# Weight rounding moved from VectorE to ScalarE and GpSimd, and maxima of the first attention merged in pairs

### What is the reference?

```python
# attention: softmax over 64 context rows per head
scores = jnp.einsum('bkgsd,bktd->bkgst', qh, kh) * scale
attn = jax.nn.softmax(scores, axis=-1)

# last stage
scale_w = jnp.maximum(jnp.max(jnp.abs(w)) / FP8_MAX, 1e-06)
w8 = (w / scale_w).astype(jnp.float8_e4m3fn)     # w_fc (1024 x 256), w_proj (256 x 1024)
h = jnp.square(jax.nn.relu(_fp8_matmul(x2d, w_fc)))
out = _fp8_matmul(h, w_proj)
x = x + jnp.tanh(g_ffn[1]) * out
```

### Which lines change?

The four maxima of a tile in the first attention become two, each over two PSUM banks. The scaling of the weights (value times inverse scale) goes to ScalarE, the floor stays on VectorE, and the sum and the difference go to GpSimd. All of that moves from steps 4 to 8 to steps 24 to 29 of the second attention (NT is 32). The two largest-magnitude reductions come a step later, TensorE's small transposes for them stand later in their step, ScalarE's loop over the steps of the second attention is unrolled, and the first rounding of the last stage's data waits for the four pieces.

```diff
+                        if NT - 6 <= t < NT - 2:
+                            rounded_weights(t - NT + 6)
+            def rounded_weights(n):                      # GpSimd
+                part = slice((n % 2) * 2 * CH, (n % 2 + 1) * 2 * CH)
+                pool.wait_ge(F["wsx"], n + 1)
+                pool.wait_ge(F["wc_done"], n + 1)
+                pool.tensor_tensor(UW8[n % 2], UW8[n % 2], CW8[n % 2], ALU.add).then_inc(F["wu_done"], 1)
+                pool.wait_ge(F["wu_done"], n + 1)
+                pool.tensor_tensor((WF8, WP8)[n // 2].rearrange("p k f -> p (k f)")[:, part], UW8[n % 2], CW8[n % 2], ALU.subtract).then_inc(F["w8_ready"], 1)
...
             def weight_magnitudes(n):                    # ScalarE
                 act.wait_ge(F["was"], 3)
                 if n >= 2:
                     act.wait_ge(F["w8_ready"], n - 1)
                 act.activation(CW8[n % 2], src, ACT.Abs, scale=FS[:, 18 + n // 2:19 + n // 2]).then_inc(F["wabs"], 1)
+                act.activation(UW8[n % 2], src, ACT.Copy, scale=FS[:, 12 + n // 2:13 + n // 2]).then_inc(F["wsx"], 1)
...
-                    if layer == 1 and known(t) and 4 <= t < 8:
-                        weight_magnitudes(t - 4)
-                sweep(act, step, LAST[layer], 12 if layer else 4)
+                    if layer == 1 and known(t) and NT - 8 <= t < NT - 4:
+                        weight_magnitudes(t - NT + 8)
+                if layer == 0:
+                    sweep(act, step, LAST[layer])
+                else:
+                    for t in range(-3, LAST[layer] + 1):
+                        step(t, t % NKD)
...
-            def weight_rounding(n):                      # VectorE: floor, sum, difference
+            def weight_floor(n):
+                dve.wait_ge(F["wabs"], n + 1)
+                dve.tensor_scalar(CW8[n % 2], CW8[n % 2], FLOOR, None, ALU.max).then_inc(F["wc_done"], 1)
...
-                    dve.wait_ge(a["mx_ready"], t * nmx + u + 1)
-                    dve.tensor_reduce(XG[q][...], bank[2 + r].rearrange("p (g n k t) -> p g n k t", n=n, k=2, t=S),
-                                      AX.X, ALU.max).then_inc(a["mx_done"], 1)
+                    elif r == 0:
+                        dve.wait_ge(a["mx_ready"], t * nmx + u + 2)
+                        dve.tensor_reduce(XG[q][...], bank8[:, 2 * 512:4 * 512].rearrange("p (r g n k t) -> p r g n k t", r=2, n=n, k=2, t=S),
+                                          AX.X, ALU.max).then_inc(a["mx_done"], 2)
...
-                        if -1 <= t < 1:
-                            weight_scales(t + 1)
+                        if 0 <= t < 2:
+                            weight_scales(t)
...
-                        if 5 <= t < 9:
-                            weight_rounding(t - 5)
+                        if NT - 7 <= t < NT - 3:
+                            weight_floor(t - NT + 7)
...
+                    dve.wait_ge(F["w8_ready"], 4)        # before the first rounding of the data
```

More of the change, by code:

```diff
@@ L469, in flamingo_block @@
     fnames = ("mxt", "mxr", "mxs", "tp_ready", "xf_ready", "am_done", "amx", "ams", "abs_ready", "c_done", "sx_ready", "u_done", "x8_ready",
-              "wam", "was", "wabs", "wc_done", "wu_done", "w8_ready", "hm_done",
+              "wam", "was", "wabs", "wsx", "wc_done", "wu_done", "w8_ready", "hm_done",
               "hr", "fs", "h_ready", "r_ready", "hs_ready", "hc_done", "hu_done", "h8_ready", "y_ready", "y_done")
@@ L1042, in weight_scales, with quantise @@
                     dve.tensor_scalar(FS[:, 18:20], FS[:, 12:14], GRID, None, ALU.mult).then_inc(F["was"], 1)
[L1044 to L1050, removed]
-            def weight_rounding(n):
[L1053 to L1058, removed]
+            def quantise(src, inv, cc, uu, n):
+                dve.wait_ge(F["abs_ready"], n + 1)
+                dve.tensor_scalar(cc, cc, FLOOR, None, ALU.max).then_inc(F["c_done"], 1)
+                dve.wait_ge(F["c_done"], n + 1)
+                dve.scalar_tensor_tensor(uu, src, inv, cc, ALU.mult, ALU.add).then_inc(F["u_done"], 1)
+            def weight_floor(n):
+                dve.wait_ge(F["wabs"], n + 1)
+                dve.tensor_scalar(CW8[n % 2], CW8[n % 2], FLOOR, None, ALU.max).then_inc(F["wc_done"], 1)
             def attention(layer, a):
@@ L1085, in maxima @@
                                               AX.X, ALU.max).then_inc(a["mx_done"], 2)
-                        return
-                    dve.wait_ge(a["mx_ready"], t * nmx + u + 1)
-                    dve.tensor_reduce(XG[q][:, gp * 2 * gpu:(gp + 1) * 2 * gpu, :].rearrange("p g (m w) -> p g m w", w=rp)[:, :, r * n:(r + 1) * n, 2 * d:2 * d + 2],
-                                      bank[2 + r].rearrange("p (g n k t) -> p g n k t", n=n, k=2, t=S),
-                                      AX.X, ALU.max).then_inc(a["mx_done"], 1)
+                    elif r == 0:
+                        dve.wait_ge(a["mx_ready"], t * nmx + u + 2)
+                        dve.tensor_reduce(XG[q][:, gp * 2 * gpu:(gp + 1) * 2 * gpu, :].rearrange("p g (r n w) -> p r g n w", n=n, w=rp)[:, :, :, :, 2 * d:2 * d + 2],
+                                          bank8[:, 2 * 512:4 * 512].rearrange("p (r g n k t) -> p r g n k t", r=2, n=n, k=2, t=S),
+                                          AX.X, ALU.max).then_inc(a["mx_done"], 2)
                 o = bank[1].rearrange("p (g k w) -> p g k w", g=G, k=nk)
@@ L1539, in round_x @@
                 if c == 0:
-                    quantise(XF[:, :, 0:CH], FS[:, 11:12], halves(cc), halves(uu), c, "")
+                    quantise(XF[:, :, 0:CH], FS[:, 11:12], halves(cc), halves(uu), c)
                     dve.wait_ge(F["u_done"], 1)
+                    dve.wait_ge(F["w8_ready"], 4)
                     dve.tensor_tensor(X8[:, :, 0:CH], halves(uu), halves(cc), ALU.subtract).then_inc(F["x8_ready"], 1)
@@ L1665, in step @@
                     j = q % 2
[L1666 to L1670, removed]
                     if inside(t - 2):
@@ L1719, in step @@
                         mm.then_inc(a["y_ready"], 1)
+                    if layer == 1 and known(t) and t == 2:
+                        pe.wait_ge(F["wam"], 2)
+                        turned_maxima(FS[:, 1:3], 1)
+                    if layer == 1 and known(t) and t == 3:
+                        spread_maxima(2, 1)
                     if layer == 1 and inside(t - 4):
```

### Where does the old version spend its time?

One profiled execution on the slowest core, in us unless ns is written; L12 is line 12 of the kernel. 1 busy time (PEld: TensorE's weight loads), 2 busy tenths in 40 slices (PEclk: granted clock), 3 DMA queues, 4 the chain that ended last, 5 costly groups with the idle time before them and its releaser, 6 DMA issues.

```text
span 1242.4 us, 31031 instructions
## 1 busy us (share of the span) xinstructions
PE 888.9 (72%) x9384; PEld 637.9 (51%) x9394; DVE 1042.8 (84%) x2556; ACT 693.2 (56%) x1306; POOL 709.6 (57%) x761
## 2 busy tenths in 40 slices
PE   5789994455518887787777777758587778666766
PEld 2445552334317776676666666635455555422433
DVE  6789997988817888988599999958998889588998
ACT  4679994455405655655455656534455555442773
POOL 3557763777777777763436555257777773182000
PEclk9899995555558999999889999968899999989887
DMA  5977772222248999998889999793233331000101
GB/s 128 269 239 228 221 228 76 90 94 98 102 141 286 348 333 341 330 332 268 265 247 323 314 323 309 243 221 94 85 87 97 97 97 38 1 1 0 34 34 68
DMA packets 198113, 221.49 MB, mean 178 GB/s; under 512 B 44957, under 2 KB 176862, under 8 KB 197726
## 3 DMA queue, kind: packets, MB, share of 16 engines
q1 hardware_dynamic: 173406, 152.72, 39.5%
q0 software_dynamic: 24576, 67.14, 16.9%
HBM read 114.66 MB, written 105.12 MB: 177 GB/s over the span
## 4 chain that ended last, share of the span: by engine, by line
DVE 16%; POOL 11%; issue 9%; DMA 6%; PE 4%; SPq 2%; ACT 2%; DVEq 0%; ACTq 0%; POOLq 0%
POOL region L741 5%; DVE arena L1585 3%; DMA arena<-xs 3%; DVE HM L1551 3%; POOL arena L741 3%; DVE x L1468 2%; DVE arena L1583 2%; POOL rs L662 1%; SPq L599 1%; DMA region<-ys,idx 1%; POOL V L741 1%; DMA arena<-ys,idx 1%; DVE arena L1083 1%; PE bank L1896 1%; PE bank L1762 1%
## 5 line engine op out<-in xcount | busy, mean ns | idle before, releaser
L1762 PE MATMUL bank<-arena,region 128*128 128x128 f16 x2496 | 231.2, 231 | 2.1 <-DVE arena L1486 1.8
L764 POOL DMA_INDIRECT xs<-V x176 | 177.6, 1009 | 69.0 <-issue 51.0
L1836 PE MATMUL bank<-arena 128*128 128x128 f16 x1536 | 155.1, 226 | 72.6 <-DMA arena<-xs 71.6
L1762 PEld LDWEIGHTS bank<-arena,region 128*128 (+1 forms) x2496 | 175.7, 104 | 10.2 <-issue 3.1
L1836 PEld LDWEIGHTS bank<-arena 128*128 128x128 f16 x1536 | 104.7, 101 | 82.4 <-DMA arena<-xs 82.2
L926 ACT COPY arena<-bank 128x1024 f16<-128x1024 f16 x96 | 96.8, 1008 | 71.3 <-PE bank L1836 69.2
L941 ACT CAST arena<-arena 64x512 f16<-64x512 f32 x96 | 59.3, 618 | 137.3 <-DVE arena L1502 136.4
L811 ACT ACTIVATE arena<-bank 128x512 f32<-128x512 f32 x192 | 108.1, 605 | 43.7 <-PE bank L1646 43.4
L1865 PE MATMUL bank<-region,arena 128*128 x384 | 93.8, 283 | 45.4 <-DVE arena L1516 31.9
L741 POOL DMA_INDIRECT arena<-ys,idx x88 | 88.5, 1006 | 60.2 <-DVE x L1468 33.5
L1486 DVE COPY arena<-bank 128x1024 f16<-128x1024 f16 x96 | 65.5, 682 | 63.8 <-PE bank L1836 61.0
(11 more groups left out here) (233 smaller groups left out, 2271.9 us busy)
## 6 DMA issues: line engine op xcount, KB each, us to landing
arena<-xs SPq DMA_DIRECT2D x384, 128.0 KB
ys<-arena SPq DMA_DIRECT2D x96, 512.0 KB
xs<-idx SPq DMA_DIRECT2D x52, 256.0 KB, 3.1
arena<-in_wpairs SPq DMA_DIRECT2D x32, 256.0 KB, 2.8
arena<-in_wpairs SPq DMA_DIRECT2D x64, 128.0 KB, 3.1
out<-arena SPq DMA_DIRECT2D x16, 256.0 KB, 2.2
xs<-idx SPq DMA_DIRECT2D x8, 384.0 KB, 3.6
xs<-V POOLq DMA_INDIRECT x176
```

Of the source, the lines that this page charges most:

```text
L764: pool.indirect_dma_start(xs[half_of(t)], bass.IndirectOffsetOnAxis(ap=at_row[:, t, n % 8:n % 8 + 1], axis=0), ROW[t % NROW], None).then_i ...
L1762: mm = pe.matmul(o, lhs(a, w, k), rhs(a, w, k), start=(n == 0), stop=(n == 3 * KT - 1))
L1836: mm = pe.transpose(tpm[q // 2][:, q % 2, m, :], RAW[g % 2][:, q, m * P:(m + 1) * P], rcv("ident"))
```

### How fast was the old version?

| what | value |
|---|---|
| median of three runs | 1240.48 us |
| profiled execution, its time / its span | 1244.6 / 1242.4 us |
| VectorE, TensorE, GpSimd, ScalarE busy | 1042.8, 888.9, 709.6, 693.2 us |
| 0 to 40 us: TensorE, VectorE, ScalarE busy | 23.83, 27.83, 19.92 us |
| 40 to 80 us: the same | 29.38, 28.18, 26.12 us |
| 120 to 160 us: the same | 37.05, 39.27, 37.30 us |
| 880 to 920 us: VectorE, ScalarE, GpSimd | 38.21, 19.80, 28.49 us |
| 920 to 960 us: the same | 36.58, 21.70, 31.98 us |
| 1040 to 1080 us: the same | 27.86, 19.77, 4.71 us |
| VectorE, a piece of weight: floor L1048, sum L1050, difference L1058 | 686, 1285, 1224 ns |
| VectorE, a floor of the last stage (L1546, same size): mean of the two in 1080 to 1090 us, mean of all 7 | 684, 1377 ns |
| GpSimd, sum and difference of the last stage, same size (L783, L785) | 2396, 2441 ns |
| ScalarE, scaling pass of the same size (L958, L961) | 1138, 1134 ns |

### What was predicted before the run?

Bounds: VectorE in the first attention, GpSimd's gathers in the second's early steps, the TensorE-ScalarE chain behind the late wait. Sum: 1240.5 - 4 - 8.5 + 1 + 5.5 + 1.5 = 1236 us, range 1228 to 1243.

### What happened to the run time?

Slower: a run takes 1.3% more time than it did.

The changed kernel took 1259.66 us (median of 10 runs, 1255.36 to 1266.51), the kernel before 1241.38 us beside it. The ratio is 1.0134, with a 95% interval of 1.0101 to 1.0168: slower by about 17 us, where 4 us less were forecast. The profiled execution of the changed kernel took 1256.42 us, its span is 1254.6 us.

The account below looks back on a forecast made before the run.

Parts of the forecast that it names:

- the merged maxima: First attention: two 1,024-wide maxima per tile instead of four 512-wide save VectorE time over some 19 tiles; 4 us off.
- the roundings taken from VectorE: Second attention, early: four rounding steps lose 3.2 us of VectorE work each, leaving GpSimd's gathers in charge; about 8.5 us off.
- the late steps: Second attention, late: floors return, 1 us on; ScalarE waits for GpSimd, 5.5 on; VectorE and GpSimd share, 1.5 on.
- The rival: First attention, raised after measuring: merged maximum frees both PSUM banks later, delaying TensorE's next scores; tiles 5.6 us apart; no chance.
- merging saves 0.28 us per tile: First attention: four maxima cost 2,728 ns per tile, two merged ones 2,444 ns; up to 5 us over some 19 tiles.
- the others were close behind: First attention, steady part: TensorE at 37.05 and ScalarE at 37.30 of 40 us, so 4 us taken from up to 5.
- ScalarE's wait for GpSimd's first difference: Second attention, step 26: third magnitude waits for the first rounding, so exponentials start near 1048.4, not 1041.89; 5.5 us on.
- the sharing between GpSimd and VectorE: Second attention, late: a last-stage floor took 1.38 us instead of 0.69 while GpSimd worked; may add 1.5 us.
- The way to a slower kernel: Second attention: ScalarE stalls for full GpSimd pairs twice, 10 to 12 us on, early gain only 3; near 1246; slower 0.14.

### Why was the prediction wrong?

The forecast was 1236 us, 4 us faster; the kernel became 17 us slower. The sum had five terms: 4 us off for the merged maxima, 8.5 off for the roundings taken from VectorE, and 1, 5.5 and 1.5 on for the late steps. The main cause of the measured outcome is not among them.

**The step that failed: merging the maxima saves 4 us in the first attention.** It cost 13.7 us by the two traces. The forecast took every other operation of VectorE to keep its length. What was missing is what a shift of VectorE's work does to its neighbours. In the kernel before, VectorE's normalisation (0.48 us, SBUF to SBUF) ended 0.14 us ahead of GpSimd's subtraction of the down weights' low part (1.16 us). After the merge the two meet, in 22 of 32 tiles, and the normalisation is held until the subtraction ends: 1.38 us. By the mean durations of 80 to 180 us a tile takes 0.88 us more for the normalisation and 0.14 for the update of x beside GpSimd's product of the values, and 0.13 less for the maxima and 0.04 for the casts of the keys: VectorE's 4.83 us of work per tile become 5.68, and 5.61 were measured from tile to tile, with VectorE never idle. **With one wait added to GpSimd that keeps its subtraction behind the normalisation, and everything else of the change in place, the ratio fell from 1.0134 to 1.0027, by 13 us; with the maxima merged alone the kernel took 1255.92 us, and 1245.29 with that wait.** The hold of VectorE's normalisation by GpSimd's subtraction is the main cause of the slower kernel, and it is shown. The rival, that the merged maximum frees its PSUM banks later and so delays TensorE, falls: with the wait the banks are freed just as late, and the tiles are 4.98 us apart.

The meeting keeps itself up. With VectorE late, TensorE's value product is late, and GpSimd waits for that before it goes on to the subtraction, 0.60 us in most tiles. So GpSimd starts relative to VectorE and not by its own clock: both slip together, 5.61 us apart. In the kernel before GpSimd hardly waited there, 1.6 us in 21 tiles, against 9.7 in 18. That this wait is what locks the two was read from the traces; that the meeting is what costs was run.

The Trainium skill, page "SBUF — State Buffer", section "SBUF: two separate sides", states that VectorE and GpSimd share one pair of SBUF ports as an exclusive lock: of a GpSimd operation and a VectorE operation that runs in a two-port mode or has two inputs in SBUF, whichever starts first holds the pair for its whole instruction, and the other blocks. The trace agrees with the lock: the held normalisation ends 0.14 to 0.15 us after the subtraction in all 22 tiles, and the maxima and the statistics of x run beside GpSimd at their usual length. Whether the normalisation runs in a two-port mode, no row shows. The trace also shows the other direction: in the kernel before, where VectorE's update of x came first, GpSimd's product was the one drawn out, to 0.47 to 0.71 us in 18 tiles, and it ended 0.26 us after the update each time; in the other tiles it took 0.40 to 0.43. Which of the two asked first after the merge, the trace does not tell. The recorded start of the normalisation is 0.08 us ahead of the subtraction in 15 tiles, but it lies before the end of its own predecessor, the update of x, and the subtraction starts within 0.01 us of that end.

**Also wrong: that merging saves 0.28 us per tile and that this would come through.** The 0.28 was a difference of mean durations, 4 x 682 and 2 x 1,222 ns; but back-to-back maxima overlap, a pair takes 1.28 us, and only 0.12 us of work per tile went away. With the hold taken out, tiles followed each other in 4.98 us, and in 4.95 before the change; with the whole change and the wait it was 5.01. VectorE had been busy for 97.5 of 100 us, but TensorE at 92.6 and ScalarE at 92.9 hand each tile back to it, and the saving came out as 2.6 us more of idle time before the maxima, in 100 us. That the others were close behind had been named, and a fifth of the gain was taken off for it; it took all of the gain.

**Right: the roundings taken off VectorE in steps 5 to 8 give 8.5 us.** 8.3 were measured (39.6 to 31.3 us), and the gathers set the pace of those steps, as two undisturbed steps of the trace before, 7.6 us each, had shown. The exact hit has some luck in it: rounding steps of 10 us against 7.6 would give 2.4 each, 9.6 in all, and the 2.2 that was used makes 8.8.

**Right in kind, too small in size: the late steps.** 8 us were forecast for them, 12.6 to 12.9 measured. ScalarE's wait for GpSimd's first difference was foreseen with its moment: exponentials forecast for 1048.4 started at 1049.3. Its price is less sure than it looks. The forecast was 5.5 us, though a delay of 6.5 us less the 2 us of slack that was named leaves 4.5. With the third and fourth piece of the weights moved one step later, 5.8 us came back in these steps, but that took away two waits of ScalarE, not one, and a stretch of TensorE at its lower clock. The mis-sized term is the sharing between GpSimd and VectorE, forecast as 1.5 us by one floor that had taken twice its time. Beside GpSimd's pair of 2.35 us each, two single sums of VectorE took 2.10 and 2.38 us instead of 0.47, and stood on the chain: 3.5 us from those two alone. A held operation lost here what was left of the other engine's instruction, not a factor of its own length. The pair itself was put at 4.7 us and took 4.82, which matters little.

**Missing from the sum: TensorE's clock.** While VectorE was held, TensorE stood idle for 4.8 us, from 1043.11 to 1047.89. The granted clock was 1.00 in this stretch of the kernel before; in the changed kernel it was 0.50 from 1046 to 1056 us, the lower level of 1.2 GHz, and eight matmuls that take 1.08 us took 1.97. In the kernel with those two pieces one step later, where these matmuls stand on the chain of waits, the six groups from there on took 5.87 us instead of 3.77. So the clock is worth an estimated 2.1 us of the late loss there, read from the traces and not run alone.

The way to a slower kernel that had been named, at 1246 us, was that ScalarE waits for a whole pair of GpSimd twice and that the early steps give only 3 us. It would have been nearer, but not for its reason. The second wait was there, at 3.2 us. The early gain was whole, though, and the first attention, where it saw no danger, was the cause.

### What carries over to other kernels?

When work on VectorE is shortened or moved, list which SBUF-to-SBUF operations of VectorE come to lie beside long GpSimd operations, in every stage with a fixed period: here a margin of 0.14 us was lost, and it cost 0.9 us per tile, and the pipeline stayed there. If they meet, put GpSimd's operation beside a VectorE operation that the trace shows at its usual length next to GpSimd, here the maxima from PSUM, by a wait if need be; here a wait gained 13 us. And an engine that is 98% busy is worth shortening only by what the next engine leaves: with two others at 93%, 2.5% less work gave nothing. Price a merge by what a back-to-back pair takes from start to end, not by twice a mean. Where a wait leaves TensorE idle for microseconds, look at the granted clock behind it; here it was halved, and the matmuls behind it took nearly twice as long.

### What did the runs show of the hardware?

- Two kinds of VectorE operation from SBUF to SBUF were held beside a GpSimd operation, to the latter's end plus 0.14 to 0.3 us: the normalisation (0.48 us became 1.38 beside 1.16) and sums of two tensors (0.47 became 2.10 and 2.38 beside 2.34 and 2.40). They are shown as busy all the while. Not held were the maxima from PSUM (0.68 us, and 1.21 to 1.23 merged) and the statistics of x from SBUF (0.36 us inside 1.15). Whether the PSUM or the kind of operation spares the maxima, no run separates.
- It goes both ways: GpSimd's product of 0.40 to 0.43 us took 0.47 to 0.71 in 18 tiles of the kernel before, where VectorE's update of x was under way, and ended 0.26 us after it.
- TensorE's granted clock fell to 0.50, the lower level of 1.2 GHz, behind an idle time that the kernel before does not have (idle from 1043.11 to 1047.89 us, 0.50 from 1046 to 1056), and eight matmuls took 1.97 us instead of 1.08.
- The length of a period can have two values by order alone: with the same operations per tile, 5.61 us and 4.98 us.
- Two 512-wide maxima from PSUM back to back take 1.27 to 1.29 us, one of 1,024 takes 1.21 to 1.23: the mean of 681 ns each counts their overlap twice.
- Steps in a stretch with a DMA share of 0.00 (1040 to 1080 us of the kernel before) repeat closely: steps 26 to 34 took 40.05 us in the kernel before and in both kernels with the maxima merged and the weights left alone, 40.46 in the kernel before with the ordering wait, and 52.6 to 53.0 in the three with the weights moved as in the change. Differences of 5 us could be read there that the medians, with runs 10 us apart, did not resolve.
